# Joins in PSUM, fewer filler matmuls, a new order of weight loads and splits, and the output stored by token tile

**Profiler page.** One profiled execution on the slowest core, in us unless ns is written; L12 is line 12 of the kernel. 1 busy time (PEld: TensorE's weight loads), 2 busy tenths in 40 slices (PEclk: granted clock), 3 DMA queues, 4 the chain that ended last, 5 costly groups with the idle time before them and its releaser, 6 DMA issues. The chain is left out here.

```text
span 382.0 us, 7434 instructions; the slowest of 8 cores (375.9 to 382.0 us)
## 1 busy us (share of the span) xinstructions
PE 350.4 (92%) x2746; PEld 282.7 (74%) x2746; DVE 259.4 (68%) x624; ACT 213.8 (56%) x449; POOL 156.7 (41%) x243
## 2 busy tenths in 40 slices
PE   8979899898999999998997999999999987798986
PEld 8568768798877765588986877665799975454776
DVE  3642476857989875468588988874476748799642
ACT  4533352442576568664463765668647239679162
POOL 3599272400018605825120059009260241999020
PEclk9999999999999999999999999999999999999999
DMA  6999329934333210000056034000000356000000
GB/s 173 294 286 327 119 52 217 216 76 119 97 108 130 85 58 0 2 0 3 3 150 182 24 124 186 3 0 4 2 7 0 96 162 238 4 2 0 3 2 27
DMA packets 15032, 34.20 MB, mean 90 GB/s; under 512 B 2234, under 2 KB 11259, under 8 KB 12940
## 3 DMA queue, kind: packets, MB, share of 16 engines
q1 hardware_dynamic: 14484, 33.26, 30.5%
q10 hardware_dynamic: 512, 0.46, 0.4%
HBM read 25.91 MB, written 0.28 MB: 69 GB/s over the span
## 5 line engine op out<-in xcount | busy, mean ns | idle before, releaser
L1347 ACT ACTIVATE probsT<-ps 128x512 f32<-128x512 f32 x128 | 73.7, 600 | 37.1 <-PE ps L975 33.7
L588 POOL TENSOR_TENSOR rstd<-veps,neg_half 128x2 f32<-128x2 f32 x15 | 10.5, 701 | 115.9 <-DVE veps L1584 101.1
L975 PE MATMUL ps<-q_ring,k_ring 128*128 128x256 f32 x256 | 54.9, 298 | 2.1 <-ACT probsT L1347 1.8
L975 PEld LDWEIGHTS ps<-q_ring,k_ring 128*128 128x128 f32 x256 | 41.7, 189 | 13.2 <-ACT probsT L1347 7.3
L1721 DVE TENSOR_REDUCE neg_max<-ps 128x1 f32<-128x512 f32 x64 | 41.3, 684 | 9.7 <-PE ps L922 9.4
L618 POOL TENSOR_TENSOR w_lo<-w,w_hi 128x256 fp32r<-128x256 f32 x64 | 46.4, 757 | 0.0
L1407 ACT ACTIVATE hid_hi<-ps,vec 128x256 fp32r<-128x256 f32 x56 | 26.6, 476 | 31.7 <-PE ps L1158 31.4
L1711 DVE TENSOR_REDUCE neg_part<-ps 128x2 f32<-128x512 f32 x64 | 40.0, 682 | 4.7 <-PE ps L913 4.7
L1851 DVE TENSOR_TENSOR hid_lo<-ps,hid_hi 128x256 fp32r<-128x256 f32 x56 | 23.2, 420 | 23.0 <-ACT ps L1408 23.0
L988 PE MATMUL ps<-probsT,v_aug 128*32 128x256 f32 x512 | 34.3, 385 | 0.0
L1158 PE MATMUL ps<-h_hi,w_hi 128*128 128x256 f32 x112 | 31.6, 305 | 1.6 <-DVE hid_lo L1851 1.5
(11 more groups left out here) (171 smaller groups left out, 832.3 us busy)
## 6 DMA issues: line engine op xcount, KB each, us to landing
w<-in_w SPq DMA_DIRECT2D x8, 1024.0 KB, 6.4
q_ring<-stage SPq DMA_DIRECT2D x29, 128.0 KB, 2.3
ada_rest<-in_ada_w SPq DMA_DIRECT2D x1, 3584.0 KB, 28.4
k_ring<-stage SPq DMA_DIRECT2D x22, 128.0 KB, 2.4
q_ring<-zeros_ones SPq DMA_DIRECT2D x5, 512.0 KB, 9.6
k_ring<-zeros_ones SPq DMA_DIRECT2D x5, 512.0 KB, 19.4
w_qkv<-in_wqkv SPq DMA_DIRECT2D x3, 768.0 KB, 4.3
rows<-in_rows SPq DMA_DIRECT2D x1, 1152.0 KB, 16.2
```

The source lines that it names most:

```text
L975: last = mm(ps[:, TS[u % 2], NC * j:NC * (j + 1)], k_ring[:, k_head(l, i), P * kt:P * (kt + 1)], q_ring[:, c, i, :], start=True, stop=True)
L1347: A(probsT[:, prob_tile(u), :], ps[:, TS[u % 2], :], ACT.Exp).then_inc(S["exp_done"], 1)
```

**Timings so far.**

| what | value |
|---|---|
| time, median of 2 runs | 387.05 us (384.49 and 389.62) |
| profiled execution | 383.83 us, span of the slowest core 382.0 us |
| spans of the 8 cores | 375.9 to 382.0 us |
| TensorE (PE) busy | 350.4 us, 92% |
| VectorE (DVE) | 259.4 us, 68% |
| ScalarE (ACT) | 213.8 us, 56% |
| GpSimd (POOL) | 156.7 us, 41% |
| granted TensorE clock, slowest core | 0.995 |

**Computes.**

```python
def reference(x, cond_1024, mask, ...):
    # block 0: one head of 256
    h = film(rmsnorm(x, norm1_w), cond, film1_w, film1_b)
    Q, K, V = h @ q_w + q_b, h @ k_w + k_b, h @ v_w + v_b
    x = x + softmax(Q @ K.T * D ** -0.5) @ V @ proj_w + proj_b
    h = film(rmsnorm(x, norm2_w), cond, film2_w, film2_b)
    x = x + gelu(h @ mlp_w1 + mlp_b1) @ mlp_w2 + mlp_b2
    # block 1: 16 query heads of 16, 4 key and value heads; block 2: 16 heads of 16
    h = _ln(x) * (1 + sc1) + sh1
    x = x + g1 * attention(h)
    h = _ln(x) * (1 + sc2) + sh2
    x = x + g2 * (gelu(h @ w1 + b1) @ w2 + b2)
    # block 3: 16 heads, a bias by distance and a mask
    h = layer_norm(x, ln1_g, ln1_b) * (1 + scale) + shift
    scores = q @ k.T / sqrt(16) - torus_dist * torus_scale[head]
    scores = where(pad, -1e30, scores)
    x = x + nan_to_num(softmax(scores)) @ v @ Wout
    h2 = layer_norm(x, ln2_g, ln2_b)
    x = x + gelu(h2 @ W1 + b1) @ W2 + b2
```

**Change tried.**

- `WARM_LAST` goes from 16 to 5 and `WARM_SHIFT` from 5 to 2 in block 2 (one filler is two instructions in the trace).
- In block 0 VectorE splits the second chunk of keys before it stores the first chunk of values, which needs the rows of biases; before, it came after.
- In block 3 the weights of the MLP are loaded ahead of the output projection's, and POOL scales the distances for heads 6 and 8 to 14 each one place earlier, ahead of the weight split that they followed.
- In block 2 the second chunk of values is projected inside the attention loop (step 3), as in block 1, no longer ahead of it.
- In the MLPs of blocks 0 to 2 the norm of the second chunk is turned one step later and ahead of the output matmuls of the step; in the second MLP pass the split of the first hidden tile is put between statistics and aggregation of the next norm.
- Reciprocals of denominators are taken in place in PSUM; the odd group's product is left in PSUM and added from there to the even group. One semaphore now tells of both.
- The last MLP sums the two token tiles in banks of their own; each is added and stored by itself.

```diff
@@ -105,10 +105,10 @@
 WARM_PEAKS = {1: 1, 2: 1}
-WARM_SHIFT = 5
+WARM_SHIFT = {1: 5, 2: 2}
 WARM_KEYS = 5
 WARM_END = 7
-WARM_LAST = 16
+WARM_LAST = 5
 LAG3V = NT - 1
@@ -382,6 +382,10 @@
+        def out_tile(l, c, i):
+
+            return ps[:, MLP_BANK[i], 0:D] if l == LAST else ps[:, MLP_BANK[c], D * i:D * (i + 1)]
+
         def hid_bank(n):
@@ -409,9 +413,6 @@
             return 0 if gg % 2 else HD
-
-        def pair(l, c, p):
-            return PAIRS * (2 * (l - 1) + c) + p + 1
@@ -556,6 +557,8 @@
                 loads = [lambda: load_proj(l, 0), lambda: load_proj(l, 1), lambda: load_w1(l), lambda: load_w2(l)]
+                if l == LAST:
+                    loads = loads[2:] + loads[:2]
                 if l < LAST:
@@ -572,9 +575,10 @@
-            sp.wait_ge(S["x2_ready"], seq(LAST, 0))
-            sp.dma_start(out, x[:, tiles(0), :]).then_inc(S["out_stored"], 16)
-            sp.wait_ge(S["out_stored"], 16)
+            for i in range(CT):
+                sp.wait_ge(S["x2_ready"], seq(LAST, 0) + i)
+                sp.dma_start(out[:, i, :], x[:, i, :]).then_inc(S["out_stored"], 16)
+            sp.wait_ge(S["out_stored"], 16 * CT)
             sp.wait_ge(S["mask_stored"], 16)
@@ -710,10 +714,10 @@
                     scale_dist(4)
+                    scale_dist(6)
                     for m in range(F // D):
+                        scale_dist(8 + 2 * m)
                         split_w1(m)
-                        scale_dist(6 + 2 * m)
-                    scale_dist(14)
                     split_weights(w_2, w2_hi, w2_lo, "ld_w2", 16 * (LAST + 1), "w2_split")
@@ -1017,7 +1021,7 @@
                 else:
-                    pe.wait_ge(S["out_joined"], pair(l, c, PAIRS - 1))
+                    pe.wait_ge(S["out_normed"], group(l, c * G + G - 1))
                 if l == 0 and c:
@@ -1033,7 +1037,7 @@
                         pe.wait_ge(S["ld_wo"], 16 + 128 * l)
-                pe.wait_ge(S["out_joined"], pair(l, 0, p))
+                pe.wait_ge(S["out_normed"], group(l, 2 * p + 1))
                 for i in range(CT):
@@ -1047,8 +1051,8 @@
                     elif s == LEAD:
-                        keep_warm(TS[2 - l], WARM_SHIFT)
-                    if s == V1_AT and l == 1:
+                        keep_warm(TS[2 - l], WARM_SHIFT[l])
+                    if s == V1_AT:
                         project_v(l, 1)
@@ -1166,9 +1170,12 @@
-                        last = mm(ps[:, MLP_BANK[c], D * i:D * (i + 1)], a[:, f % RING, tok], w[:, f, :],
-                                  start=(f == 0 and k == 0 and i == 0), stop=(f == FT - 1 and k == 2), skip_group_check=True)
-                last.then_inc(S["mlp_used"], 1)
+                        last = mm(out_tile(l, c, i), a[:, f % RING, tok], w[:, f, :],
+                                  start=(f == 0 and k == 0 and (i == 0 or l == LAST)), stop=(f == FT - 1 and k == 2), skip_group_check=True)
+                    if (l, f) == (LAST, FT - 1):
+                        last.then_inc(S["tile_summed"], 1)
+                if (l, f) != (LAST, FT - 1):
+                    last.then_inc(S["mlp_used"], 1)
@@ -1176,6 +1183,8 @@
                         hidden(l, c, f)
+                    if c == 0 and l < LAST and f == FT - 1:
+                        turn_normed(l, 1, 1)
                     if f >= LAGM:
@@ -1201,8 +1210,6 @@
                             proj(l, 1)
-                    if c == 0 and l < LAST and f == 6:
-                        turn_normed(l, 1, 1)
                     if c == 1 and f == NORM_AT:
@@ -1239,7 +1246,7 @@
                     project_q(l, 1)
-                if l != 1:
+                else:
                     project_v(l, 1)
@@ -1560,7 +1567,7 @@
-            def norm_stats(l, which, c):
+            def norm_stats(l, which, c, between=None):
                 n = norm(l, which, c)
@@ -1569,6 +1576,8 @@
                 last.then_inc(S["stats_ready"], 1)
+                if between:
+                    between()
                 dve.wait_ge(S["stats_ready"], n)
@@ -1662,6 +1671,12 @@
+            def last_residual():
+                dve.wait_ge(S["x_added2"], added_no(LAST, 1, 0))
+                for i in range(CT):
+                    dve.wait_ge(S["tile_summed"], i + 1)
+                    TT(x[:, i, :], x[:, i, :], out_tile(LAST, 0, i), ALU.add).then_inc(S["x2_ready"], 1)
+
             def residual(l, which, c):
@@ -1736,40 +1751,52 @@
-            def spread_rec(l, gg, den):
-
-                n = group(l, gg)
+            def own_columns(gg):
+
+                own = slice(HD, Q4) if gg % 2 else slice(0, HD)
+                return rec_x[:, gg % 2, :, :].rearrange("p i (j e) -> p i j e", j=GH)[:, :, :, own]
+
+            def spread_rec(g, den):
+
+                V.reciprocal(rec[:, g % 2, :, :], den).then_inc(S["rec_ready"], 1)
+                dve.wait_ge(S["rec_ready"], group(LAST, g))
+                wide = rec[:, g % 2, :, :].unsqueeze(3).broadcast_to([P, CT, GH, HD])
+                TT(own_columns(g), wide, wide, ALU.max).then_inc(S["rec_spread"], 1)
+
+            def reciprocals(l, gg):
+
+                n, col = group(l, gg), den_col(gg)
+                dve.wait_ge(S["dtr_ready"], n)
                 if n == 1:
                     dve.wait_ge(S["rec_cleared"], 1)
-                V.reciprocal(rec[:, gg % 2, :, :], den).then_inc(S["rec_ready"], 1)
+                den = ps[:, W[1], 0:NC].rearrange("p (i j e) -> p i j e", i=CT, j=GH)[:, :, :, col:col + 1]
+                V.reciprocal(den, den).then_inc(S["rec_ready"], 1)
                 dve.wait_ge(S["rec_ready"], n)
-                own = slice(HD, Q4) if gg % 2 else slice(0, HD)
-                wide = rec[:, gg % 2, :, :].unsqueeze(3).broadcast_to([P, CT, GH, HD])
-                TT(rec_x[:, gg % 2, :, :].rearrange("p i (j e) -> p i j e", j=GH)[:, :, :, own], wide, wide, ALU.max).then_inc(S["rec_spread"], 1)
-
-            def reciprocals(l, gg):
-                dve.wait_ge(S["dtr_ready"], group(l, gg))
-                spread_rec(l, gg, ps[:, W[1], 0:NC].rearrange("p (i j e) -> p i j e", i=CT, j=GH)[:, :, :, den_col(gg)])
+                V.tensor_copy(own_columns(gg), den.broadcast_to([P, CT, GH, HD])).then_inc(S["rec_spread"], 1)
...
                 r = ps[:, spread_bank(l, gg), 0:NC]
-                if l < LAST:
+                if l < LAST and g % 2 == 0:
                     TT(o, o, r, ALU.mult).then_inc(S["out_normed"], 1)
+                elif l < LAST:
+
+                    TT(r, o, r, ALU.mult).then_inc(S["out_scaled"], 1)
+                    dve.wait_ge(S["out_scaled"], (group(l, gg)) // 2)
+                    TT(va[:, c, g - 1, :], va[:, c, g - 1, :], r, ALU.add).then_inc(S["out_normed"], 1)
                 else:
-                    low = low32[:, gg % 2, :]
+                    low, at = low32[:, gg % 2, :], 5 * (g // 2) + 2 * (g % 2)
                     TT(o, o, r, ALU.mult).then_inc(S["guard_ready"], 1)
-                    dve.wait_ge(S["guard_ready"], 2 * gg + 1)
+                    dve.wait_ge(S["guard_ready"], at + 1)
                     TSC(low, o, 0.0, None, ALU.min).then_inc(S["guard_ready"], 1)
-                    dve.wait_ge(S["guard_ready"], 2 * gg + 2)
-                    STT(out=o, in0=o, scalar=0.0, in1=low, op0=ALU.max, op1=ALU.add).then_inc(S["out_normed"], 1)
-                if g % 2:
-                    dve.wait_ge(S["out_normed"], group(l, gg))
-                    even = va[:, c, g - 1, :]
-                    TT(even, even, o, ALU.add).then_inc(S["out_joined"], 1)
+                    dve.wait_ge(S["guard_ready"], at + 2)
+                    STT(out=o, in0=o, scalar=0.0, in1=low, op0=ALU.max, op1=ALU.add).then_inc(S["guard_ready" if g % 2 else "out_normed"], 1)
+                    if g % 2:
+                        dve.wait_ge(S["guard_ready"], at + 3)
+                        TT(va[:, c, g - 1, :], va[:, c, g - 1, :], o, ALU.add).then_inc(S["out_normed"], 1)
@@ -1836,7 +1863,7 @@
                             dve.wait_ge(S["p3_ready"], GU * (g + 1))
-                            spread_rec(LAST, g, den3[:, :, GH * g:GH * (g + 1)])
+                            spread_rec(g, den3[:, :, GH * g:GH * (g + 1)])
                     u = s - LAG3T
@@ -1855,9 +1882,12 @@
                     residual(l, 1, 0)
-                    norm_stats(l + 1, 0, 0)
+                    norm_stats(l + 1, 0, 0, lambda: split_hidden(l, 1, 0))
                 for f in range(FT):
-                    split_hidden(l, c, f)
+                    if c == 0 and l < LAST and f == FT - 1:
+                        norm_mod(l, 1, 1, lambda: split_hidden(l, 0, FT - 1))
+                    elif c == 0 or f:
+                        split_hidden(l, c, f)
                     if c == 0 and l == 0:
@@ -1877,8 +1907,6 @@
                             norm_scale(l, 1, 1)
-                    if c == 0 and l < LAST and f == 6:
-                        norm_mod(l, 1, 1)
                     if c == 1:
@@ -1908,8 +1936,8 @@
```

(8 more changed lines are left out.)

**Predicted.** TensorE, busy 92% of the span, mostly limits wins to its idling or fillers on the path. Terms 2.4 + 1.8 + 2.8 + 1.0 + 0.8 = 8.8 us gave 375.0 or 378.3; 376.5 us was taken, range 371.5 to 381.0.

**Effect.** Faster: a run takes 3.0% less time than it did.

| | before | after |
|---|---|---|
| time, median | 385.88 us (10 runs) | 373.0 us (11 runs, 372.53 to 374.23) |
| profiled execution | 383.83 us | 372.97 us |
| span of the slowest core | 382.0 us (core 3) | 371.2 us (core 0) |
| spans of the 8 cores | 375.9 to 382.0 us | 368.8 to 371.2 us |
| PE busy | 350.4 us (92%) | 346.3 us (93%) |

The ratio is 0.9695 with an interval of 0.9661 to 0.9729: faster by 3.05%, or 11.7 us.

What follows compares the result with a forecast made beforehand.

Steps and rivals of the forecast that it cites:

- The wait in block 3: Block 3, inside: heads 6 and 8 first and weights issued 5 us earlier end POOL's stall, ScalarE filling some: 2.8 us.
- The late rows of biases in block 0: Block 0: key split no longer behind the store awaiting bias rows; first scores near 24.4 instead of 26.78: 2.4 us.
- The fillers ahead of block 3: Block 3, start: 20 filler instructions instead of 42; key transfers then set the start, near 309.8 instead of 311.55: 1.8 us.
- Block 2's fillers and value projection: Block 2: six filler instructions less give 0.8 us; later value projection fills an idle stretch, mostly held back: 1.0 us together.
- The new order in the MLPs and the store in halves: Hidden splits moved forward and the output stored in halves: 0.8 us together.
- The joins through PSUM: PSUM joins: same count of operations, so they give nothing.
- the strongest way to a slower kernel: PSUM joins and later norm turn hold TensorE 1 us at eight joins and three MLPs: 389 us; slower by over 2%: 0.02.

**Why the prediction was right, and where its terms were off.**

The kernel got faster by 3.05%, about 11.7 us of 384.8 (373.0 after), where 376.5 us was forecast and the terms summed to 8.8 us. The main cause is a wait in block 3 that the change took away. Before, on the core that ended last, GpSimd stood 12.19 us for the MLP weights with the distance bias of head 6 behind them in its list, and VectorE starved 3.38 us for that head. With this one cause put back, and all else as after, the kernel took 380.22 us instead of 373.0. The forecast had this mechanism and the sign of every large term; that its sum was no further off is in part luck, as terms that were too small and terms that were too large went against each other.

- **The wait in block 3, forecast at 2.8 us.** The mechanism was right and the size too small. By itself it is worth about 3.65 us: fillers and attention of block 3 took 62.24 us before and 58.59 us with the wait gone and the old fillers, medians of the cores (the two kernels differ in the smaller parts too). Beside the new fillers it is worth 5.7 us in these stretches, and 7.2 us in the time of the kernel, which goes by the slowest core. The step that failed is that ScalarE, nearly full, would have work left for some of the wait. It took up next to nothing: on the five cores of the kernel before whose clock stayed at 1.00, the attention was 1.9 to 4.0 us above the 48.93 us that it takes without the wait, and VectorE's waits for heads 6 and 8 on these cores are 2.0 to 4.1 us, in the same order. The forecast also left out the 0.69 us for head 8. And on three cores the wait brought a cost of its own, about 1.2 us: TensorE idled 1.6 to 2.0 us, and its clock fell. On cores 4, 5 and 6 of the kernel before, the granted clock was 0.71 to 0.76 in the window from 326 to 330 us, behind the wait, and these cores needed 54.3 to 54.7 us for the attention, where core 3, at 1.00 after 1.49 us of idling, needed 52.9. The Trainium skill, page "TensorE: Matmul & The Clock Gate", section "HAM oscillation — how this bites in real kernels", describes the same shape: TensorE waits for data, is throttled meanwhile, and the work behind the wait starts cold. The traces agree: with the wait put back beside the new fillers, the granted clock of one core was 0.50 behind an idle time of 5.04 us.
- **Which half of it.** The loads put first and GpSimd's new order are two cures for one ill. With the load order put back alone the kernel took 373.32 us, with GpSimd's order alone put back 373.65 us, with both 380.22 us.
- **The late rows of biases in block 0, forecast at 2.4 us.** VectorE stored values, which need these rows, ahead of a key split that TensorE's scores need. Right for the start: the scores began at 24.38 us instead of 26.78 on the core that ended last before. The step stopped there and left out that TensorE's idle 2.83 us had halved its clock for what followed: twelve matmuls took 4.59 us, and take 3.01. So that core gained 4.0 us. But only cores whose rows land late gain anything: three of the eight before, by 2.4, 1.0 and 0.1 us in the start, and the clock had fallen on the first alone. With the old order put back the kernel took 374.99 us, 2.0 us more.
- **The fillers ahead of block 3, forecast at 1.8 us.** The start came 1.7 us earlier at the median, and 2.3 us on core 3. The new limit is the landing of a key transfer, as forecast, on six cores, where it came 0.09 us ahead of the first scores and TensorE idled 0.1 to 1.1 us behind the fillers; on two the fillers still set the start. The forecast took all of it as gain, but 0.55 us went back in the attention: on seven of the eight cores the granted clock was below 1.00 between 304 and 310 us, on core 6 at 0.50 from 305 to 308 us, while with the old fillers it stayed at 1.00. Two of these seven lost nothing by it, so how much of the 0.55 us is the clock's stays open. With the old fillers put back the kernel took 373.6 us, 0.6 us more, which lies within the spread of the kernel after (372.53 to 374.23 us).
- **Block 2's fillers and value projection, forecast at 1.0 us.** The start of the transposed scores came 0.9 us earlier at the median, and the attention behind it, which now holds the projection, is 0.24 us longer: 0.65 us. On three cores the start came up to 2.4 us earlier, as their clock had been at half there. The parts of this term were not run apart.
- **The new order in the MLPs and the store in halves, forecast at 0.8 us together.** Too small. The stretches of the three MLPs are 0.42, 1.35 and 0.22 us shorter, and all three came back to 0.01 us when that order was put back, at 374.8 us, 1.8 us more. What the forecast missed is block 1: TensorE waited 0.85 us there for a normalisation on VectorE that took 1.70 us, and 0.16 us when the turn stood one step later. The last MLP with the store in halves is 0.38 us shorter to the end of the span; it was not run by itself.
- **The joins through PSUM, forecast at nothing.** The attention of block 1, which holds seven of its eight groups and is otherwise as it was, took 60.15 us before and 59.97 after, medians of cores that spread from 59.85 to 60.23 before. No hold of 1 us at each join, which was to be the strongest way to a slower kernel, appears. The joins were not run by themselves.

The differences of the single parts put back, 7.2 + 2.0 + 1.8 + 0.6, sum to 11.6 us. That this is near the measured 11.7 proves little: the 7.2 us were taken beside the new fillers, where the wait costs more than it did before, and block 2 and the store are not in the sum.

**What to carry to other kernels.**

Look for an instruction that waits for a late transfer with urgent work behind it in the same engine's list: a pending split or store that is not urgent should stand behind what others wait for, and either issuing the transfer earlier or moving the urgent work ahead may be enough. Price such a wait in full unless a trace shows work that fills it, and with the clock as well: here it fell behind the wait on three cores of eight, for about 1.2 us more. And look for waits behind fillers before cutting them, since an earlier start only lengthens a wait that a transfer ends: here the wait went from 3.9 us at most to 6.8.

**What the runs showed of the hardware.**

- TensorE's clock fell after rather short idle times, but not after each. With the old order of block 0 put back, one core idled 1.76 us ahead of the scores, and the twelve matmuls took 4.60 us, not 3.01; another idled 1.55 us at the same place, and they took 3.02. In the kernel before, after 2.83 us, they took 4.59 us, and the granted clock was 0.79 over the window from 24 to 32 us.
- The landing of one and the same transfer differs by core and execution. In one execution of the kernel before, the bias rows kept VectorE waiting 4.00 us on core 3, 2.65 on core 4, 1.82 on core 0, 1.44 on core 6, and not at all on the other four. With the same order put back later, core 3 did not wait, and core 2 waited 3.04 us.
- VectorE's scaling of 1024 columns took 1.61 us while POOL scaled its own head in the same time, and POOL's took 2.48; apart they take 0.75 and 2.04. This is of one core with GpSimd's order put back; on three others VectorE's took 1.5 to 1.6 us at the same place.
- The executions of the kernel after agree far better (372.53 to 374.23 us) than those of before (382.92 to 395.25 us). That late rows are a part of this is seen in the spread of 2.7 us when they were put back; the rest was not traced.
